# The second product of seven experts on whole fp32 GELU results, in place of their high and low parts

**Profiler page.** The page is one execution under the profiler, slowest core; times in us unless marked ns, Lnnn a source line. Parts: engine busy times, 40 slices in busy tenths (PEclk is TensorE's granted clock), DMA queues, the critical chain, the costliest instruction groups (busy, mean ns, idle before and its releaser), DMA issues.

```text
span 646.3 us, 9101 instructions
## 1 busy us (share of the span) xinstructions
PE 565.9 (88%) x2619; PEld 435.4 (67%) x2619; DVE 535.5 (83%) x916; ACT 301.0 (47%) x509; POOL 255.8 (40%) x144
## 2 busy tenths in 40 slices
PE   2796988998893765787988999999999999999997
PEld 1474767676673544466766887887878878878885
DVE  5933645546769889894989999999999999999997
ACT  1053454545754443664533454454544544544441
POOL 1116052451356546574855233252242342252221
PEclk9899899999987999998989999999999999999999
DMA  8111020200010000003211211212213112101014
GB/s 246 32 33 33 2 66 0 62 4 0 2 34 0 0 0 1 1 0 103 69 65 33 86 45 32 99 33 68 62 36 94 41 56 66 65 32 64 34 54 142
DMA packets 18917, 30.64 MB, mean 47 GB/s; under 512 B 1301, under 2 KB 11850, under 8 KB 18890
## 3 DMA queue, kind: packets, MB, share of 16 engines
q1 hardware_dynamic: 18314, 30.05, 14.7%
q10 hardware_dynamic: 576, 0.26, 0.2%
HBM read 24.93 MB, written 2.23 MB: 42 GB/s over the span
## 4 chain that ended last, share of the span: by engine, by line
PE 35%; DVE 31%; issue 13%; DMA 11%; POOL 4%; ACT 3%; DVEq 2%; SPq 0%; ACTq 0%; POOLq 0%
PE big L731 11%; PE turn L731 10%; DVE h_hi L1070 7%; DMA work<-gate_rows 7%; PE big L646 4%; DVE gated L1090 4%; DVE cand L1151 4%; PE summ L681 3%; DVE h_lo L1075 3%; PE turn L666 2%; DMA x<-L_attn_x 2%; PE big L616 2%; DVE neg_max L947 1%; DMA outT<-raw 1%; DVE work L966 1%
## 5 line engine op out<-in xcount | busy, mean ns | idle before, releaser
L364 POOL TENSOR_TENSOR outT<-outT,gated 128x512 f32 (+1 forms) x67 | 102.9, 1536 | 209.1 <-DVE gated L1090 209.1
L731 PE MATMUL turn<-h_hi,w_hi 128*128 128x512 f32 x288 | 116.0, 403 | 7.5 <-DVE h_lo L1075 7.5
L571 ACT ACTIVATE probT<-big,bias_now 128x512 f32<-128x512 f32 x116 | 76.2, 689 | 93.1 <-PE big L731 87.8
L731 PE MATMUL big<-xT_hi,w_hi 128*128 (+1 forms) x288 | 118.4, 411 | 1.0 <-issue 0.4
L731 PE MATMUL big<-xT_lo,w_hi 128*128 (+1 forms) x288 | 116.0, 403 | 0.0
L731 PE MATMUL big<-xT_hi,w_lo 128*128 (+1 forms) x288 | 115.8, 402 | 0.0
L571 ACT ACTIVATE prob<-big,bias_now 128x512 f32<-128x512 f32 x116 | 76.4, 689 | 82.8 <-PE big L731 69.4
L731 PE MATMUL turn<-h_lo,w_hi 128*128 128x512 f32 x288 | 113.4, 394 | 0.0
L731 PE MATMUL turn<-h_hi,w_lo 128*128 128x512 f32 x288 | 112.7, 391 | 0.0
L1075 DVE TENSOR_TENSOR h_lo<-probT,h_hi 128x1024 fp32r<-128x1024 f32 x58 | 98.2, 1694 | 2.0
L1075 DVE TENSOR_TENSOR h_lo<-prob,h_hi 128x1024 fp32r<-128x1024 f32 x58 | 97.3, 1677 | 2.0
(11 more groups left out here) (169 smaller groups left out, 806.8 us busy)
## 6 DMA issues: line engine op xcount, KB each, us to landing
work<-gate_rows SPq DMA_DIRECT2D x32, 512.0 KB, 3.7
w_raw<-L_ffn_W SPq DMA_DIRECT2D x16, 256.0 KB, 4.2
outT<-raw SPq DMA_DIRECT2D x12, 256.0 KB, 3.5
out<-x SPq DMA_DIRECT2D x8, 256.0 KB, 3.3
x<-L_attn_x SPq DMA_DIRECT2D x1, 512.0 KB, 4.5
work<-cos SPq DMA_DIRECT2D x1, 512.0 KB, 5.5
work<-sin SPq DMA_DIRECT2D x1, 512.0 KB, 6.4
w_raw<-L_ffn_Ws SPq DMA_DIRECT2D x2, 256.0 KB, 3.9
```

What stands on the lines that cost most here:

```text
L364: g.tensor_tensor(o, o, gated[:, par, :], ALU.add).then_inc(s_acc, 1)
L571: a.activation(h[par][:, f, :], hbank[f], ACT.Gelu_apprx_tanh, bias=bias[:, f:f + 1]).then_inc(s_gelu, 1)
L731: m = t.matmul(out_ap, ww[:, w, at:at + P], xx, start=(first and n == 0), stop=(last and n == 2))
```

**Starting point.**

| | before |
|---|---|
| time, median of 3 runs | 652.41 us (651.35 to 652.77) |
| span of the profiled execution | 646.3 us |
| busy, whole span: TensorE, VectorE, ScalarE, GpSimd | 565.9, 535.5, 301.0, 255.8 us |
| busy in 500 to 540 us (40 us) | 39.60, 39.51, 19.21, 14.79 us |
| granted TensorE clock in 500 to 540 us | 1.00 |
| granted TensorE clock, mean of the span | 0.974 |
| second product, the matmuls of `h_hi` by `w_hi` | 288, idle before them 7.5 us in all, ended by VectorE's `h_lo` |

**Reference program.**

```python
x = x + attention(layernorm(x))                     # one head of 128, causal, rotary
xf = layernorm(x).reshape(4096, 128)
gate = top_2S_of(softmax(xf @ gate_weight.T))        # [8, 4096], zeros where a token is not chosen
h = gelu(einsum('sd,edf->esf', xf, W1) + b1)         # 8 experts, 512 hidden
y = einsum('esf,efd->esd', h, W2) + b2               # back to 128
out = einsum('es,esd->sd', gate, y) + gelu(xf @ Ws1 + bs1) @ Ws2 + bs2
x = x + out.reshape(4, 1024, 128)
```

**Patch.** From expert 2 on, ScalarE still writes the GELU result `h` in fp32, and TensorE multiplies it, as it is, by the fp32 weights in `w_raw`: four products a position for the second product in place of twelve fp32r matmuls. VectorE's splits of `h` for these experts are gone. The first product keeps its three fp32r matmuls. As `w_raw` is now read until the last second product of its expert, the load of the next weights waits for that product and comes after the first load of gates. The shared expert and expert 1 are as before.

```diff
             def load(e, next_par):
-                if next_par is not None:
-                    sp.wait_ge(s_wlo, e + 1)
-                    load_expert(next_par, w1_of(e), w2_of(e))
                 for cp in range(NC // 2):
                     sp.wait_ge(s_gated, e * NC + (2 * cp - 1))
                     load_gates(e, cp)
+                    if next_par is not None and cp == 0:
+                        sp.wait_ge(s_wlo, e + 1)
+                        sp.wait_ge(s_y, e * NC)
+                        load_expert(next_par, w1_of(e), w2_of(e))
...
+            def gelu_whole(s, par, bias):
+                act.wait_ge(s_y, s - 1)
+                for f in range(NF):
+                    act.wait_ge(s_h, s * NF + (f + 1))
+                    a.activation(h[par][:, f, :], hbank[f], ACT.Gelu_apprx_tanh,
+                                 bias=bias[:, f:f + 1]).then_inc(s_gelu, 1)
...
             def expert(e, par, split):
-                gelu(e * NC, 0, bias)
-                gelu(e * NC + 1, 1, bias)
+                gelu_whole(e * NC, 0, bias)
+                gelu_whole(e * NC + 1, 1, bias)
...
-                        gelu(e * NC + (cp * 2 + j), j, bias)
+                        gelu_whole(e * NC + (cp * 2 + j), j, bias)
...
+            def output_whole(s, w, par, f):
+                if f == 0:
+                    pe.wait_ge(s_gated, s - 1)
+                pe.wait_ge(s_gelu, s * NF + (f + 1))
+                m = t.matmul(turn[par][:], w_raw[:, w, F + f * P:F + (f + 1) * P], h[par][:, f, :],
+                             start=(f == 0), stop=(f == NF - 1))
+                if f == NF - 1:
+                    m.then_inc(s_y, 1)
...
-            def position(e, c, s, w, par, w_before):
+            def position(e, c, s, w, par, w_before, out_of=output_whole):
                 for f in range(NF):
                     hidden(c, s, w, f)
                 for f in range(NF):
-                    output(s - 1, w_before, 1 - par, f)
+                    out_of(s - 1, w_before, 1 - par, f)
...
             def expert(e, last=False):
-                split_hidden(e * NC, 0)
                 gate(e * NC - 1, e - 1, NC - 1, 1, (e - 1) * 4)
-                split_hidden(e * NC + 1, 1)
                 gate(e * NC, e, 0, 0, (e - 1) * 4 + 1)
                 with nc.vector.Fori(1, NC // 2) as cp:
-                    split_hidden(e * NC + (cp * 2), 0)
                     gate(e * NC + (cp * 2 - 1), e, cp * 2 - 1, 1, (e - 1) * 4 + cp)
...
-                    split_hidden(e * NC + (cp * 2 + 1), 1)
                     gate(e * NC + (cp * 2), e, cp * 2, 0, (e - 1) * 4 + (cp + 1))
```

More of the change, by code:

```diff
@@ L848, in position, with expert @@
                 for f in range(NF):
-                    output(s - 1, w_before, 1 - par, f)
-            def expert(e, w):
+                    out_of(s - 1, w_before, 1 - par, f)
+            def expert(e, w, before=output_whole):
                 pe.wait_ge(s_wlo, e + 1)
-                position(e, 0, e * NC, w, 0, 1 - w)
+                position(e, 0, e * NC, w, 0, 1 - w, before)
                 position(e, 1, e * NC + 1, w, 1, w)
@@ L857, in expert @@
                         position(e, cp * 2 + j, e * NC + (cp * 2 + j), w, j, w)
-            expert(2, 0)
+            expert(2, 0, output)
             with nc.tensor.Fori(1, E // 2 - 1) as ep:
@@ L884, in _ @@
             for f in range(NF):
-                output(NE * NC - 1, 0, 1, f)
+                output_whole(NE * NC - 1, 0, 1, f)
             pe.wait_ge(s_res, NC - 2)
```

**After the run.** Change in run time: +3.6%.

The changed kernel takes 674.4 us (median of 4 runs, 673.5 to 676.2) beside 651.9 us for the kernel before: the ratio is 1.0364, 95% interval 1.0326 to 1.0401. It is slower by some 22.5 us, and by far less than the 39 us forecast; the time lies nearly 10 us under the lower end of the range. In a second set of runs the same kernel took 676.2 us against 647.9 for the kernel before, a ratio of 1.0418 (1.0375 to 1.0461), so the loss is 21 to 30 us over the two sets.

What follows compares the result with a forecast made beforehand. The prediction took TensorE as the bound, with VectorE close behind until relieved of its splits. From 652.4 us it added 44 us for TensorE's longer positions and took off 5 us of waits: 691 us, between 684 and 700.

Steps and rivals of the forecast that it cites:

- the direction: Whole kernel: slower by over 0.2%, chance 0.96; within 0.2%, 0.01; faster by over 0.2%, 0.03.
- a cost of 5 us for changing from fp32 to fp32r: TensorE, once a position: the first fp32r matmul after fp32 holds its successor 0.32 us, not 0.23; 0.09 us more.
- a relief of 5 us: TensorE at the change of expert: the wait for VectorE's splits goes, 7 x 0.67 = 5 us back.
- TensorE sets the pace, and the fp32 instructions cost 0.43 us each: Second product, experts two to eight: TensorE paces; eight instructions a position take 3.44 us against 2.74.
- cheaper fp32 instructions: Rival, dense stretch: fp32 instructions start 0.23 us apart, second product 1.9 us, kernel near 606 us; no separate chance given.
- a lower clock: Rival, TensorE under denser fp32 work: a lower granted clock pushes the time up; no size or separate chance given.
- 44 us for TensorE: TensorE, experts two to eight: each position grows by 0.79 us, over 56 positions 44 us.
- VectorE is the second limit close behind: Stretch the change acts on, before it: VectorE busy 39.51 of 40 us, just behind TensorE's 39.60.
- The 3.8 us of casts and subtractions a position: VectorE: the change takes this work away, leaving about a sixth, so the pacing falls wholly to TensorE.
- ScalarE and the later loads stay off the path: ScalarE's four GELUs, 2.7 us a position, and later weight loads, some 40 us to land and be split, cost nothing.

**Why the prediction was wrong.**

The forecast was 691 us, between 684 and 700; the direction was right and the size was not. The measured time is 674.4 us. The main cause of the measured loss: a whole fp32 product of 128x512 is two matmul instructions that start 0.43 us apart, so the second product of a position costs TensorE 3.43 us where twelve fp32r matmuls, 0.23 us apart, cost 2.75. With VectorE's splits left out on both sides, the whole products alone add 38.1 us to the traced time (377.4 us against 339.2 from the store of the gates to the end). Against this, TensorE no longer waits for VectorE's splits, which had cost the kernel before 12 us: with the splits left out alone, it took 636.3 us beside 647.9. The sum is 26 us by the traces; the measured ratio, 1.0364 with an interval of 1.0326 to 1.0401, stands for 21 to 26 us. Two terms of the forecast's sum failed: a cost of 5 us for changing from fp32 to fp32r, which isn't there, and a relief of 5 us, which is 12.

- **TensorE sets the pace, and the fp32 instructions cost 0.43 us each.** Right. They do so in the dense stretch as they did in the attention, and the kernel with two of four products left out has positions of 4.51 us in place of 6.23, 0.43 us for each instruction taken away. The granted clock of the changed kernel was 1.00 from 500 to 540 us, so neither of the other ways that the forecast had named, cheaper fp32 instructions and a lower clock, came. The Trainium skill, FP8 and Floating Point Precision, TensorE Precision Notes, says that true FP32 makes four passes through the array; the trace agrees roughly, if an fp32r matmul is counted as one pass: an fp32 product takes 0.86 us beside its 0.23 us, 3.7 times as long.
- **The change from fp32 to fp32r costs 0.09 us a position, 5 us in all.** Wrong: it costs nothing. The position measures 6.23 us and not 6.34. The 0.09 us had been read off the first fp32r matmul behind four transposes, whose successor came 0.32 us later in place of 0.23. But that record starts before the last fp32 instruction has run out, and the surplus is this instruction's own time. The transposes show it themselves: the four span 0.60 us, of which the last takes 0.27, so they start 0.11 us apart, and from the first of them, at 631.35 us, to the successor at 632.02 it is 0.67 us, which is 4 x 0.11 and one 0.23, with nothing over. Behind an instruction of 0.43 us the successor comes after 0.63 us, and the 3.66 us from the start of the eight instructions of a whole second product are 8 x 0.43 and one 0.23. The forecast counted the same time twice. In place of 44 us for TensorE it should have had 0.68 x 56 = 38; 5 of the 6 us are this penalty, and the rest is rounding.
- **The waits given back are worth 5 us.** The mechanism was right and the size was wrong: 12 us. The 0.67 us were the loss per expert in the steady stretch, taken for all seven, and put at the change of expert. The timeline has the wait elsewhere, in an expert's fifth position, behind GpSimd's split of the next weights. The runs show 0.69 us in each of experts 3 to 7, 3.5 us in all, and 8.5 us in the entry to expert 2 (its second to fifth positions), which the forecast never looked at: these four positions took 30.7 us, and 22.2 with the splits left out. TensorE stood five times for the low parts, up to 1.9 us at a time, and after the first wait seven matmuls came 0.43 us apart in place of 0.23, at the lower of the clock's two levels, 1.2 GHz (granted clock 0.50 from 325.6 to 328.5 us). That is 7 x 0.2 = 1.4 us of the 8.5. The number that should have warned was in the page before: 7.5 us of idle time ahead of the second product's matmuls. 5.5 us of it lie in the entry, and the time lost to the lower clock isn't in it.
- **VectorE is the second limit close behind.** Right for the steady stretch: 39.51 of 40 us busy. It is a limit only while TensorE's position is short. With the splits kept under the whole products, the later experts cost nothing more, since 6.23 us leave VectorE room to catch up, and only the entry costs 5.5 us. The 3.8 us of casts and subtractions a position that the change was to take from VectorE was too low: it counts each at its shortest, without GpSimd beside it. In 500 to 540 us VectorE's busy time fell from 39.51 to 4.51 us, which is from 5.6 to 0.7 us a position, an eighth and not a sixth. Nothing in the sum rests on it.
- **ScalarE and the later loads stay off the path.** Right: TensorE's only wait from the entry to the end of the changed kernel is 0.6 us at the very end, for the last gate, and a kernel that left out the splits and kept the loads of weights where they had been had the whole relief of 12 us.

Both misses push the same way, 6 us too much cost and 7 us too little relief, 13 us together; by the traces that is the whole of it, 39 against 26. The measured difference was 22.5 us in one set of runs and 28 us in another, so what is left lies within the scatter of the runs.

Of the entry's 8.5 us, how much belongs to VectorE's own work and how much to gates and additions that come late isn't settled: with the first two splits cut to one column the kernel gained only 4.1 us by the traces, because a gate that stood ahead of the third split then waited 3.7 us for its load. Either way, the wait reaches TensorE through the splits alone: with all of them left out it waited for nothing there.

**What to carry to other kernels.**

Count what a format costs by the distance between starts in a full stream, and count a stream to the start of what follows it: the surplus of the first instruction behind it may be the last one's own time. When an engine is relieved, read the stretches where something else runs beside it, here the first positions after the experts before, and not only the steady loop: over two thirds of the relief lay in four positions of fifty-six. And fewer, wider products are no saving as such: four fp32 products took 3.43 us where twelve fp32r ones took 2.75.

**What the hardware showed that was not expected.**

VectorE's splits take longer when GpSimd works at the same time. In the kernel before, VectorE and then GpSimd in the middle of expert 3:

```profile
382.87 0.68 DVE L1070 CAST h_hi<-prob 128x1024 fp32r<-128x1024 f32 x1
383.58 1.22 DVE L1075 TENSOR_TENSOR h_lo<-prob,h_hi 128x1024 fp32r<-128x1024 f32 x1
...
386.10 2.19 DVE L1075 TENSOR_TENSOR h_lo<-probT,h_hi 128x1024 fp32r<-128x1024 f32 x1
388.22 2.90 DVE L1070 CAST h_hi<-probT 128x1024 fp32r<-128x1024 f32 x1
```

```profile
385.55 1.67 POOL L364 TENSOR_TENSOR outT<-outT,gated 128x512 f32<-128x512 f32 x1 [3.69 <-DVE gated L1090]
387.17 3.39 POOL L358 TENSOR_TENSOR w_lo<-w_raw,w_hi 128x1024 fp32r<-128x1024 f32 x1
```

The same cast takes 0.68 us alone and 2.90 under GpSimd's subtraction of the weights, and the same subtraction 1.22 us alone and 2.19 under its addition; GpSimd pays too, as its subtraction of weights takes 3.39 us here and 2.35 in the changed kernel, its addition 1.67 and 1.29. The 2.90 us cast ends 0.6 us after GpSimd's subtraction, as if it had stood still until then. The low part behind it, from 391.15 to 392.37 us, is what TensorE waits for at 392.43 us. The Trainium skill, SBUF — State Buffer, Who interferes with whom, says that a VectorE instruction with two inputs in SBUF contends with a GpSimd one that reads there, and that casts can do so too; the trace agrees.

TensorE's clock fell after a short wait. In the kernel before, TensorE stood still for 1.9 us ahead of 324.44 us, and from 325.6 to 328.5 us its matmuls came at the lower level, with a granted clock of 0.50; from 318 to 325.5 us it had been 0.99. A wait of this length didn't always bring it down: with VectorE's splits kept under the whole products TensorE waited 1.89 us in its entry, and the granted clock stayed at 1.00 from 318 to 354 us.
